# Both ends of attention and of the feed-forward: constants moved to GpSimd, stacks on two queues, a free bank in the drain, the first weight tile in three pieces

### Which function is being tuned?

```python
x = x + attn(_layernorm(x))     # 16 heads of 32, sequence 512
x = x + ffn(_layernorm(x))      # 512 -> 1536 -> 512
x = x + mixer(_layernorm(x))
x = x + ffn(_layernorm(x))

def attn(h):
    q, k, v = (proj(Wq, bq), proj(Wk, bk), proj(Wv, bv))
    scores = jnp.einsum('bhqd,bhkd->bhqk', q, k) / math.sqrt(hd)
    entropy = -jnp.sum(jnp.exp(logp) * logp, axis=-1, keepdims=True)
    smoothness = -jnp.abs(scores[..., 1:] - scores[..., :-1]).mean(axis=-1, keepdims=True)
    scores = scores - truth_penalty + balance_adjustment + order_bonus + justice_adjustment + harmony_smooth
    out = jnp.einsum('bhqk,bhkd->bhqd', jax.nn.softmax(scores, axis=-1), v)
    return out.transpose(0, 2, 1, 3).reshape(B, S, D) @ Wo.T + bo

def ffn(h):
    gate = jax.nn.silu((h @ fp8(gate_w)) * gate_scale)
    up = (h @ fp8(up_w)) * up_scale
    return ((gate * up) @ fp8(down_w)) * down_scale
```

### What does the change do?

At the start, the constants that VectorE made in a chain ahead of its loop are made by GpSimd, except for two reciprocals, and the copy of `dt_bias` goes to ScalarE. The identity is loaded first and has its own semaphore. The head's query stack of group 0 is issued from ScalarE's queue, and the difference stack of group 1 comes after that group's key and query stacks. VectorE makes group 0's parts before the moments of batch 2. In the drain, the pair of heads before the last sums into bank 6 instead of `VSUM`; output products and three quarters of the transposes for the next phase move to other steps, and the table load on ScalarE ahead of the last layer norm is left out. In the feed-forward, weight tile 0 comes in three DMAs of 256 KB, each with its own semaphore, and in the last batch the products `down` of the last two tiles are interleaved token tile by token tile.

```diff
+            FILL = {5: (0,), 7: (1,), 9: (2, 3), 13: (4,), 15: (5,)}
+            FILL_2 = {17: (0, 1), 21: (2,), 23: (3,)}
...
+            def sum_bank(p):
+                return bank[PA if p == 2 * NG - 2 else VSUM]
...
+                    sp.dma_start(ident[:], identity).then_inc(ph["ident_in"], 16)
                     sp.dma_start(XB[:, 0], x[0].rearrange("(t p) n -> p t n", p=P)).then_inc(ph["first0"], 16)
...
-                    stack_qk(0)
+                    stack_k(0)
                     stack_d(0)
...
                     for G in range(NG + 2):
                         store_piece(G - 1, 2)
-                        if G + 1 < NG:
+                        if 1 <= G and G + 1 < NG:
                             stack_d(G + 1)
...
                         if G + 1 < NG:
-                            stack_qk(G + 1)
+                            stack_k(G + 1)
+                            stack_q(G + 1)
+                        if G == 0:
+                            stack_d(1)
...
                         if im % PAIR == 0:
-                            if m >= PAIR:
-                                pe.wait_ge(ph["scaled"], m // PAIR)
+                            if p == 2 * NG - 2:
+                                pe.wait_ge(ph["v_ready"], NG)
+                                pe.wait_ge(ph["shift_l"], NG)
+                                pe.wait_ge(ph["x_out"], NO)
+                            elif p == 2 * NG - 1:
+                                pe.wait_ge(ph["scaled"], p - 1)
+                            elif p >= 1:
+                                pe.wait_ge(ph["scaled"], p)
...
-                        e = n - (NS + 1)
-                        if e == 0:
+                        if n == NS + 1:
                             pe.wait_ge(ph["ent"], NS)
-                        if 0 <= e < 2 * (TT - 1):
+                        for e in FILL.get(n - NS, ()):
                             output(NO + LAST[1 + e // 2], e % 2)
-                        e = m - (NS - GT + 4)
-                        if 0 <= e < TT:
-                            output(NO + e, 2)
+                        for t in FILL_2.get(n - NS, ()):
+                            output(NO + t, 2)
+
+                    pe.wait_ge(ph["scaled"], 2 * NG - 1)
+                    layernorm_turn(pe, ph, TURNED, (0, 1, 2))
                     for t in LAST:
                         output(NO + t, GROUPS - 1)
-                    pe.wait_ge(ph["x_out"], NO + 1)
-                    layernorm_turn(pe, ph, 4)
+                    layernorm_turn(pe, ph, TURNED, (3,))
...
+                    act.wait_ge(ph["q_parts"], 2)
+                    for i, part in enumerate((QH, QH, QL)):
+                        move(act, ph["Qs"][HD * i:HD * (i + 1), 0], ph["tmp"][:, part, :], ph["stk_qk0"])
...
                         if n == NS + 10:
-                            layernorm_scalar(act, ph)
+                            layernorm_scalar(act, ph, load=False)
...
                     mean_weights(0)
                     split_key(0)
                     query(0)
                     split_query(0)
                     split_difference(0)
+                    moments(2)
+                    normalised(2)
                     moments(3)
+                    mean_weights(1)
+                    query(1)
                     normalised(3)
                     stats(0)
-                    mean_weights(1)
-                    query(1)
                     stats(1)
-
-                    linked(dve.memset(ones32[:, :], 1.0))
...
-                    dve.tensor_copy(ones_row, one).then_inc(ph["terms"], 1)
-                    dve.wait_ge(ph["terms"], 1)
                     maximum(0)
...
@@ gpsimd
                     key_products(0)
+                    linked(pool.tensor_scalar(terms32, pos, coef[0:ROW_TERMS, C_O:C_O + 1], None, ALU.mult))
...
+                    pool.tensor_copy(ones_row, one).then_inc(ph["terms"], 1)
...
                     key_products(1)
...
@@ ffn
-                    for i in range(FT):
+                    for m, done in enumerate(("w_in0", "w_up0", "w_down0")):
+                        sp.dma_start(ph["wf"][:, 0, m].bitcast(F32), ffn_q[0][:, 512 * m:512 * (m + 1)]).then_inc(ph[done], 16)
+                    for i in range(1, FT):
...
-                            if i >= 1:
+                            if i >= 1 and (i < FT - 2 or b < BATCH - 1):
                                 down(b, i - 1)
+                        if b == BATCH - 1:
+                            down(b, FT - 3)
                         if has_next(b):
                             turn(b)
-                        down(b, FT - 1)
+                        if b < BATCH - 1:
+                            down(b, FT - 1)
+                        else:
+                            for t in range(TT):
+                                down(b, FT - 2, (t,))
+                                down(b, FT - 1, (t,))
```

More of the change, by code:

```diff
@@ L161, in layernorm_scalar, with layernorm_turn @@
             act.activation(ln_r[:, :], ln_v[:, :], ACT.Exp, scale=-0.5).then_inc(ph["rstd"], 1)
-        def layernorm_turn(pe, ph, to):
-            for k in range(KT):
+        def layernorm_turn(pe, ph, to, ks=range(KT)):
+            for k in ks:
                 for t in range(TT):
@@ L492, in weigh @@
                             h, k = pair_order(im + e)
-                            pe.matmul(bank[VSUM][HD * h:HD * (h + 1), :], V[:, gm % 2, k, HD * h:HD * (h + 1)],
+                            pe.matmul(to[HD * h:HD * (h + 1), :], V[:, gm % 2, k, HD * h:HD * (h + 1)],
                                       ph["PT"][:, (m + e) % NPT, :], start=(k == 0), stop=(k == TT - 1),
@@ L498, in weigh @@
                             o = (HD * h + P // 2) % P
-                            last = pe.matmul(bank[VSUM][o:o + HD, :], ones32[:, :], ph["PT"][:, (m + e) % NPT, :],
+                            last = pe.matmul(to[o:o + HD, :], ones32[:, :], ph["PT"][:, (m + e) % NPT, :],
                                              start=(k == 0), stop=(k == TT - 1), tile_position=(0, o))
@@ L574, in first @@
                                 project(G, name, k)
-                    pe.wait_ge(ph["loaded"], 16 * NCONST)
-                    pe.wait_ge(ph["c_chain"], 3)
+                    pe.wait_ge(ph["ident_in"], 16)
+                    turn(0)
+                    first(0)
+                    pe.wait_ge(ph["c_chain"], 2)
                     d_ = COLS["dt_b"]
@@ L709, in _ @@
                                 act.wait_ge(ph["scaled"], p - 1)
-                            act.activation(rz[v, :], bank[VSUM][z, :], ACT.Exp, scale=-1.0)\
+                            act.activation(rz[v, :], sum_bank(p)[z, :], ACT.Exp, scale=-1.0)\
                                 .then_inc(ph["rz_ready"], 1)
@@ L863, in _ @@
[L863 to L886, removed]
@@ new lines, in _ @@
+                    linked(pool.memset(ends, 0.0))
+                    pool.wait_ge(ph["ident_in"], 16)
+                    linked(pool.tensor_copy(ends[:, 0:2], ident[:, 0::HDIM]))
+                    linked(pool.memset(ones32[:, :], 1.0))
+                    linked(pool.memset(top[:, :], DT_TOP))
+                    linked(pool.memset(one, 1.0))
+                    linked(pool.memset(dtw[:, :, :], 0.0))
+                    pool.wait_ge(ph["loaded"], 16 * NCONST)
+                    pool.wait_ge(ph["gate_exp"], 2)
@@ new lines, in _ @@
+                    pool.tensor_scalar(sg, sg, 1.0, None, ALU.add).then_inc(ph["gate_sum"], 1)
+                    linked(pool.tensor_scalar(negA[:, :], negA[:, :], -1.0, None, ALU.mult))
+                    b_, c_, p_, w_ = (COLS[k] for k in ("Bp", "Cp", "Dp", "dt_w"))
+                    linked(pool.tensor_tensor(bc[:, :], col[:, b_:b_ + MT], col[:, c_:c_ + MT], ALU.mult))
+                    linked(pool.tensor_scalar(bc[:, :], bc[:, :], 0.25, None, ALU.mult))
+                    linked(pool.tensor_scalar(skip[:, :], col[:, p_:p_ + MT], 0.25, None, ALU.mult))
@@ new lines, in _ @@
+                    for e in range(2):
+                        linked(pool.tensor_scalar(dtw[:, :, e], col[:, w_:w_ + MT], hmask[:, HDIM * e:HDIM * e + 1],
+                                                  None, ALU.mult))
+                        linked(pool.tensor_scalar(dtw[:, :, e], dtw[:, :, e], 0.5, None, ALU.mult))
+                    pool.wait_ge(ph["gate_inv"], 1)
+                    for k, (g, f) in {C_T: (0, -0.01), C_B: (1, 0.1 / math.log(SEQ)), C_O: (2, 1.0),
+                                      C_J: (3, 0.1), C_H: (4, -0.1 / (SEQ - 1))}.items():
+                        linked(pool.tensor_scalar(coef[:, k:k + 1], sg[:, g:g + 1], f, None, ALU.mult))
@@ L1046, in _ @@
+                    linked(pool.tensor_copy(row_terms[:, :], terms32))
+                    linked(pool.tensor_tensor(order_l, terms32[64:ROW_TERMS, :], order_l.bitcast(F32), ALU.subtract))
+                    pool.tensor_copy(ones_row, one).then_inc(ph["terms"], 1)
```

(17 more changed lines are left out.)

76 lines of the change are left out of this document (40 added, 36 removed).

### What did one profiled run look like?

The page is one execution under the profiler, slowest core; times in us unless marked ns, Lnnn a source line. Parts: engine busy times, 40 slices in busy tenths (PEclk is TensorE's granted clock), DMA queues, the critical chain, the costliest instruction groups (busy, mean ns, idle before and its releaser), DMA issues. The chain is left out here.

```text
span 1554.2 us, 20486 instructions
## 1 busy us (share of the span) xinstructions
PE 1468.7 (94%) x6816; PEld 1016.4 (65%) x6816; DVE 1061.7 (68%) x2017; ACT 777.0 (50%) x1675; POOL 479.2 (31%) x517
## 2 busy tenths in 40 slices
PE   5799999999999999879999998999999979999997
PEld 3455545555555554368888886777777758888886
DVE  6878888888888888234554545788888864545444
ACT  2668888788888788512122123655555621121210
POOL 0566667666664320200110103433333310101010
PEclk9789999999999999989999998999999989999999
DMA  8877776676666550062000001000000023000000
GB/s 266 117 137 115 117 130 103 103 135 109 108 109 116 68 68 1 28 252 80 1 1 1 1 1 55 28 1 1 1 1 1 1 92 159 28 1 27 1 27 27
DMA packets 64407, 101.70 MB, mean 65 GB/s; under 512 B 5524, under 2 KB 26780, under 8 KB 64304
## 3 DMA queue, kind: packets, MB, share of 16 engines
q1 hardware_dynamic: 64304, 100.40, 31.4%
HBM read 48.59 MB, written 13.63 MB: 40 GB/s over the span
## 5 line engine op out<-in xcount | busy, mean ns | idle before, releaser
L1141 PE MATMUL bank<-ffn_nH,ffn_wf 128*128 128x512 f32 x768 | 301.7, 393 | 13.2 <-DMA ffn_wf<-ffn_q 13.2
L1141 PE MATMUL bank<-ffn_nL,ffn_wf 128*128 128x512 f32 x768 | 301.1, 392 | 0.0
L1200 ACT ACTIVATE ffn_h<-bank,col 128x512 f32<-128x512 f32 x96 | 66.3, 690 | 409.0 <-PE bank L1141 409.0
L1231 DVE SCALAR_TENSOR_TENSOR ffn_h<-bank,col,ffn_h 128x512 f32<-128x512 f32 x96 | 72.1, 751 | 272.8 <-PE bank L1141 272.8
L1088 POOL TENSOR_TENSOR X<-X,ffn_N 128x512 f32<-128x512 f32 x28 | 35.4, 1295 | 571.6 <-DVE ffn_N L1221 571.6
L716 ACT ACTIVATE att_PT<-bank,coef 128x512 f32<-128x512 f32 x256 | 174.9, 685 | 67.5 <-PE bank L477 66.4
L911 DVE SCALAR_TENSOR_TENSOR att_E<-bank,att_nmax,att_E 128x512 f32<-128x512 f32 x256 | 189.7, 741 | 4.3 <-ACT att_E L674 3.9
L674 ACT ACTIVATE att_E<-bank,att_nmax 128x512 f32<-128x512 f32 x256 | 175.5, 686 | 7.5 <-DVE att_nmax L799 7.3
L461 PE MATMUL bank<-att_Ds,att_Qs 96*128 96x512 f32 x256 | 171.3, 669 | 8.5 <-DVE att_Ab L906 3.4
L799 DVE TENSOR_REDUCE att_nmax<-bank 128x1 f32<-128x512 f32 x256 | 174.3, 681 | 2.2 <-PE bank L449 1.7
L1141 PEld LDWEIGHTS bank<-ffn_nH,ffn_wf 128*128 128x128 f32 x768 | 145.8, 190 | 44.3 <-DMA ffn_wf<-ffn_q 13.8
(11 more groups left out here) (175 smaller groups left out, 2854.3 us busy)
## 6 DMA issues: line engine op xcount, KB each, us to landing
ffn_wf<-ffn_q SPq DMA_DIRECT2D x24, 768.0 KB, 11.9
att_Ks<-att_tmp SPq DMA_DIRECT2D x48, 256.0 KB, 5.8
att_Qs<-att_tmp SPq DMA_DIRECT2D x48, 256.0 KB, 10.2
att_Ds<-att_tmp SPq DMA_DIRECT2D x48, 256.0 KB, 6.0
ffn_q<-wreg SPq DMA_DIRECT2D x36, 256.0 KB, 10.9
X<-x SPq DMA_DIRECT2D x8, 1024.0 KB, 5.4
out<-X SPq DMA_DIRECT2D x16, 256.0 KB, 2.0
wreg<-w_gate SPq DMA_DIRECT2D x12, 256.0 KB, 3.0
```

What stands on the lines that cost most here:

```text
L1141: mm = pe.matmul(bank[2 * j + i % 2][:, :], w[:, k, :], part[:, k, :], start=(k == 0 and part is ph["nH"]), stop=(k == KT - 1 and part is ...
```

### How fast was the old version?

| | us |
|---|---|
| median of 3 runs | 1561.09 |
| lowest, highest | 1558.85, 1561.19 |
| profiled execution | 1556.06 |
| its span | 1554.2 |
| TensorE busy in the span | 1468.7 |
| VectorE busy | 1061.7 |
| ScalarE busy | 777.0 |
| GpSimd busy | 479.2 |

### What happened to the run time?

Change in run time: -1.2%.

| | before | after |
|---|---|---|
| median, us | 1561.08 (4 runs) | 1540.01 (4 runs) |
| lowest to highest, us | 1558.85 to 1561.19 | 1538.01 to 1542.81 |
| profiled execution, its span, us | 1556.06, 1554.2 | 1538.01, 1535.7 |

The ratio is 0.9876, with a 95% interval of 0.9856 to 0.9897: the kernel is 1.2% faster. The medians are 21.1 us apart.

The account below looks back on a forecast made before the run. The prediction took the edges of phases, where engines wait for one another, as the place of gain; its terms for start, drain and feed-forwards summed to 16.5 us, hence 1544.6, stated as 1545 us, 8 in 10 between 1539 and 1553.

Parts of the forecast that it names:

- the start: Attention's start: loop about 4 us earlier without VectorE's constants, plus 4 us from group 1's query-stack wait; 8 us in all.
- the drain: Attention's end: free bank, moved outputs, transposes in the last gap and dropped table load together save about 4 us.
- the feed-forwards: Both feed-forward phases: smaller first weight pieces save 3 us together, interleaved last products 1.5 us; 4.5 us in all.
- The free bank: Attention's drain: removes TensorE's wait of a pair for the bank (1.37 us before 652.00); part of about 4 us.
- the dropped table load: Attention's drain: leaving out ScalarE's table load was counted within the saving of about 4 us, without its own size.
- The half that dealt with the constants: Attention's start: VectorE's 6.6 us chain goes, the difference stack limits next near 47 us, loop about 4 us earlier.
- the 4 us for the wait ahead of group 1: Attention, group 1: key and query stacks ahead of the difference stack remove most of a 4.6 us wait; 4 us.
- the interleaved last products: Feed-forward's end: interleaving lets VectorE's chain, whose last sum starts at 1549.06, begin earlier; 1.5 us.
- The slower way that was named: Attention's start: GpSimd's chain precedes its key products and constant rows, stacks come later; about 1566 us, chance of slower 0.03.
- the 9 us "now saved": In the slower case, TensorE would wait more than the 9 us that the forecast called now saved.

### Why was the prediction right in its total, and not in its terms?

The forecast was 1545 us, 1539 to 1553, and 1540.01 was measured. The sum of 16.5 us stands against 18.5 us between the profiles and 21.1 between the medians, but hardly a part of it had its size: the start was forecast at 8 us and gave 3.8, the drain at 4 and gave 8.3, the feed-forwards at 4.5 and gave about 6. That the total came near is in part luck, as the first two errors cancel.

**The main cause of the outcome is attention's drain, above all where its output products are placed.** The forecast gave the drain 4 us; it gave 8.3 (from ScalarE's logarithm for the last group of heads to the next phase's loads, 49.1 us before and 40.8 after). With the whole drain put back the kernel took 1551.12 us, at a ratio to the kernel before of 0.9953 instead of 0.9876. With the placing of the outputs alone put back it took 1546.00 us, at 0.9929, and the stretch was 46.7 us, 5.8 longer: TensorE again ran through steps dense with outputs and then waited for ScalarE's exponentials in steps that had none. The term was mis-sized because it went by two waits, 1.37 and 2.10 us, where TensorE was idle for 9.8 us of the stretch, 7.2 of them in six waits that the trace lists. Its busy time, 7.7, 8.5 and 6.6 us of ten in three stretches in a row, would have shown it. The other part is the end of the drain: from VectorE's start on its last product to the next phase it took 10.3 us before and 7.5 after, as twelve transposes now fill the gap and the eight output matmuls behind them take 3.70 us at full clock instead of 5.25. No run put the transposes back alone; the end took 7.5 us with the bank or the placing alone put back and 10.2 with the whole drain put back, and the table load that was dropped stood 21 us ahead of the end. That leaves the transposes.

**The free bank was named as a part of the saving, and it has none.** With the bank alone put back the drain took 40.9 us, against 40.8 with it, and the kernel 1542.77 us, at a ratio of 0.9904, whose interval (0.9879 to 0.9929) overlaps that of the changed kernel. It rested on a misread row: the forecast took TensorE's 1.37 us ahead of 652.00 us for a wait for the bank. The row names ScalarE's exponential, which came late because ScalarE did 1.2 us of work on the finished pair's normalisers first. With the placing alone put back the same 1.37 us stood there although the second bank was in use; the moved outputs cover it, the bank does not. Of the dropped table load (1.28 us of ScalarE) no separate share can be seen: the outputs' 5.8 us and the end's 2.8 already make more than the 8.3.

**The start was forecast at 8 us and gave 3.8 in the profile.** The half that dealt with the constants was right in kind: VectorE's 6.6 us chain is off the path, the limit behind it is the stacks of group 0, and in the profile the loop begins 3.4 us earlier (forecast: 4). That this size fits owes something to the profile taken. In six profiles with the query stack on ScalarE's queue the first exponential came at 48.0 to 51.7 us, which is 4.2 to 0.5 us ahead of the kernel before (52.2), and the logarithm for the last group came from 3.8 us ahead of it to 0.1 us behind. The start waits there for the query stack on its new queue in place of the difference stack; with it on SyncE's queue again the first exponential came at 46.9 us, without a wait for the query stack ahead of the first score, in one profile. The forecast also left out that VectorE's first layer norm no longer waits behind a constant: TensorE's first projections start 2.3 us earlier (16.51 us instead of 18.82), and so the stacks come earlier. No run put the constants back alone.

**The step that failed is the 4 us for the wait ahead of group 1.** Ahead of that group's first scores TensorE used to wait 4.6 us for the query stack; the new order of the transfers was to save this, and the whole time shows nothing of it: with the old order alone put back the kernel took 1539.43 us, at a ratio of 0.9855 (0.9825 to 0.9885), against 0.9876 (0.9856 to 0.9897). What was overlooked is that the nine transfers of the group take 20.5 to 21.0 us from their first issue to the end of the wait for the last one, in either order. So the difference stack comes last instead, VectorE pauses 1.8 us for it and TensorE 2.2 us behind it. The wait for the query stack did go and the lead at ScalarE's logarithm for the first group was 8.3 us, but 4.1 were given back by the logarithm for the second. Behind its pause TensorE is busy without a gap, at a granted clock of 0.50 (1.2 GHz) from 80 to 84 us and 0.60 on average to 88. Before, the clock was at 0.94 from 84 to 88 us, behind the longer wait. With the old order put back, counted from the loop's first exponential, the first logarithm came 4.6 us later and the second only 1.4 us later, less than the 1.8 us by which six profiles with the new order differ among themselves. The Trainium skill, in "TensorE: Matmul & The Clock Gate", section "What's actually happening", says that the clock is set by how busy the engine has been; the rows agree in that each fall to 0.50 here follows idle time. Part of the difference is where the half clock fell: before, the clock was at 0.50 from 78 us on while TensorE still waited until 79.79, so 1.8 us of it met no work; in the changed kernel TensorE worked from 76.75 us and the clock was at 0.50 from 77 us on. Why it also lasted longer there stays open. That the traffic of rounding the feed-forward's weights makes the stack late is ruled out: with the rounding begun one group later the pause (2.0 us) and the half clock remained and the kernel took 1542.17 us at a ratio of 0.9890.

**The feed-forwards were forecast at 4.5 us and gave 5.9, with 0.5 more in the mixer between them.** The two phases took 278.9 instead of 280.2 us and 277.4 instead of 282.0; in seven profiles with them changed they took 278.6 to 279.2 and 277.2 to 278.0, while the unchanged mixer varied by 1.9 us, so its 0.5 us says nothing. Counted from the issue of the loads, the first SiLU came 1.1 us earlier in the first feed-forward (7.75 to 6.62 us) and 2.1 earlier in the second (8.08 to 6.03), where 1.5 each were forecast. By the twelfth tile this lead was 0.2 us in the first and 2.5 in the second. What came behind it, 2.1 us in the second (1.5 forecast) and 1.1 in the first, which the forecast left out, is put down to the interleaved last products. This is read from the traces; no run undid the pieces or the interleaving alone.

The slower way that was named, constants on GpSimd ahead of its key products, did not come: GpSimd had its coefficients at 15.68 us and the keys only came to it at 21.57. Its price of 1566 us had no working, and the 9 us "now saved" that it leans on are 8 in the forecast's own sum.

### What carries over to other kernels?

Where a pipeline drains, look at how busy the limiting engine is in each stretch and spread the work that is free to move over the steps that have none, before you give it more buffers: the placing was worth 5.8 us and the bank nothing. Before a wait is put down to a buffer, read what the engine that it names did just ahead. A wait that goes away ahead of a dense stretch can be worth less than its length; count the lead at the next marks, not at the wait. When the transfers that a step needs take a fixed time together, a new order only moves the wait; what counts is when the first is issued and which one is needed first. Keeping them on one queue in the order of need gave the earliest start here, in one profile.

### What did the runs show of the hardware?

- TensorE's clock took longer to come back behind a 2.2 us pause than behind one of 4.6: 0.50 and 0.60 in the two four-microsecond stretches from 80 us, against 0.50 and 0.94 in the kernel before. With the drain put back, a ten-microsecond stretch with 36 matmuls, busy for 9.7 us, was granted 0.74, where the kernel before, with the same order of work and 39 matmuls busy for 8.5 us, had 1.00.
- The nine transfers of 256 KB that fill a group's stacks from another on-chip buffer, issued from one queue, took 20.5 to 21.0 us from the first issue to the end of the wait for the last, for group 1 in three kernels with two orders; in the stretches of four microseconds from 64 to 72 us the changed kernel moved 124 to 125 GB/s.
- Group 0's nine transfers, with one of the three stacks on a second queue, let the first exponential come at anything from 48.0 to 51.7 us in six profiles; on one queue it came at 46.9 us in one. The low DMA rates near 45 us with two queues (microseconds at 55 to 128 GB/s from 42 to 47 us) are not the second queue's doing: with one queue there are microseconds at 76 to 111 GB/s there too.
